# Top-k attention: masks of dropped keys moved from VectorE to ScalarE, their tails to GpSimd, and the maximum added in one matmul pass

## What was changed

ScalarE makes the mask as `relu(STEEP * thr - STEEP * y)`, which is 0 for a kept key and large and positive for a dropped one; TensorE subtracts it by a negated identity, `fall_b`. GpSimd computes `edge = STEEP * thr` and the mask's tails. The row maximum is rounded to bf16 once and added in one pass instead of a high and a low part. In ScalarE's step the mask comes after `take_heads` and before the counts; in GpSimd's step the tails come first. VectorE's `choose` signals that a group is decided.

```diff
-NEG = -1.0e30
+NEG = -1.0e15
+STEEP = 2.0 ** 60
...
+                pool.affine_select(out=T.fall_b[:, :], in_=T.fall_b[:, :], compare_op=ALU.not_equal, fill=-1.0, base=0,
                                    pattern=[[-1, P]], channel_multiplier=1).then_inc(s_const, 1)
...
             def across_tail(g):
...
-                pe.matmul(out, mt[:, q, :, :].rearrange("p u c -> p (u c)"), T.ident_b[:, :], start=False, stop=False,
-                          skip_group_check=True)
-                pe.matmul(out, nl[:, q, :, :].rearrange("p u c -> p (u c)"), T.ident_b[:, :], start=False, stop=True,
+                pe.matmul(out, mt[:, q, :, :].rearrange("p u c -> p (u c)"), T.fall_b[:, :], start=False, stop=True,
                           skip_group_check=True).then_inc(s_tl, 1)
...
             def across(g, us):
...
-                        pe.matmul(out[:, j * P:(j + 1) * P], mb[:, q, u, j * P:(j + 1) * P], T.ident_b[:, :],
+                        pe.matmul(out[:, j * P:(j + 1) * P], mb[:, q, u, j * P:(j + 1) * P], T.fall_b[:, :],
                                   start=False, stop=False, skip_group_check=True)
                     every = T.ident_b[:, :].unsqueeze(1).to_broadcast([P, t + 1, P])
-                    pe.matmul(out, nh[:, q, u:u + 1].to_broadcast([P, P]), every, start=False, stop=False,
-                              skip_group_check=True)
-                    pe.matmul(out, nl[:, q, u, 0:1].to_broadcast([P, P]), every, start=False, stop=True,
+                    pe.matmul(out, nh[:, q, u:u + 1].to_broadcast([P, P]), every, start=False, stop=True,
                               skip_group_check=True).then_inc(s_st, 1)
...
+            def mask(g):
+                q, wd = g % 2, width(g)
+                if g >= 2:
+                    act.wait_ge(s_tl, g - 1)
+                    act.wait_ge(s_mt, g - 1)
+                act.wait_ge(s_chosen, g + 1)
+                act.wait_ge(s_edge, g + 1)
+                for u in range(GH):
+                    act.activation(mb[:, q, u, 0:wd], y[:, g % YR, u, 0:wd], ACT.Relu, bias=edge[:, q, u:u + 1],
+                                   scale=-STEEP).then_inc(s_mb, 1)
...
                     if mine(b, k - LAG - 1):
                         take_heads(k - LAG - 1)
+                    if mine(b, k - LAG):
+                        mask(k - LAG)
                     if mine(b, k - 1):
                         act.wait_ge(s_thr1, k)
...
-            def negate(g):
+            def lift_rows(g):
...
-                link(pool.tensor_scalar(nmax[:, q, :], ymax[:, g % YR, :], -1.0, None, ALU.mult))
-                link(pool.tensor_tensor(nmax[:, q, :], nmax[:, q, :], own_heads(shift[:, place_of(g)[1], :], g),
-                                        ALU.add))
-                link(pool.tensor_copy(nh[:, q, :], nmax[:, q, :]))
-                pool.tensor_tensor(nl[:, q, :, :], ...).then_inc(s_neg, 1)
+                link(pool.tensor_tensor(most[:, :], ymax[:, g % YR, :], own_heads(shift[:, place_of(g)[1], :], g),
+                                        ALU.subtract))
+                pool.tensor_scalar(nh[:, q, :], most[:, :], -1.0, None, ALU.mult).then_inc(s_lift, 1)
+
+            def mask_tails(g):
+                q, t = g % 2, place_of(g)[1]
+                if g >= 2:
+                    pool.wait_ge(s_tl, g - 1)
+                pool.wait_ge(s_lift, g + 1)
+                pool.wait_ge(s_mb, (g + 1) * GH)
+                pool.tensor_tensor(mt[:, q, :, :], mb[:, q, :, (t + 1) * P:(t + 1) * P + PRE],
+                                   nh[:, q, :].unsqueeze(2).to_broadcast([P, GH, PRE]), ALU.subtract).then_inc(s_mt, 1)
...
                 ins.then_inc(s_rank, 1)
+                pool.tensor_scalar(edge[:, q, :], thr[:, q, 0, :], STEEP, None, ALU.mult).then_inc(s_edge, 1)
...
                 for k in steps(b):
+                    if mine(b, k - LAG):
+                        mask_tails(k - LAG)
                     if mine(b, k - 3):
                         find_rank(k - 3)
...
             def choose(g):
                 q, wd = g % 2, width(g)
                 dve.wait_ge(s_flag, g + 1)
+                dve.wait_ge(s_edge, g + 1)
...
-                            dve.memset(thr[:, q, 0, u:u + 1], 0.1 * NEG)
+                            dve.memset(edge[:, q, u:u + 1], 0.1 * NEG * STEEP)
                             dve.drain()
+                dve.sem_inc(s_chosen, 1)
-
-            def mask(g, u):
-                q, wd = g % 2, width(g)
-                dve.tensor_scalar(mb[:, q, u, 0:wd], y[:, g % YR, u, 0:wd], thr[:, q, 0, u:u + 1], NEG, ALU.is_lt,
-                                  ALU.mult).then_inc(s_mb, 1)
-
-            def mask_tails(g):
...
                     if k - 1 in steps(b) and has_burst(b, k - 1):
                         exchange(b, k - 1)
-                    if mine(b, k - LAG):
-                        free_masks(k - LAG)
-                    for u in range(GH):
-                        if mine(b, k - LAG):
-                            mask(k - LAG, u)
-                    if mine(b, k - LAG):
-                        mask_tails(k - LAG)
```

More of the change, by code:

```diff
@@ L96, in place @@
     T.mask_b = sb("mask_b", [P, DIAG], BF16)
+    T.fall_b = sb("fall_b", [P, P], BF16)
     T.ps = ctx.enter_context(nc.psum_tensor("ps", [P, 8, 512], F32))
@@ L144, in _ @@
                 pool.memset(T.ident_b[:, :], 0.0).then_inc(s_zero, 1)
+                pool.memset(T.fall_b[:, :], 0.0).then_inc(s_zero, 1)
                 pool.memset(T.half[:, :], -0.5).then_inc(s_zero, 1)
@@ L148, in _ @@
                     pool.memset(T.iota16[:, e:e + 1], float(e)).then_inc(s_zero, 1)
-                pool.wait_ge(s_zero, 6 + DEPTH)
+                pool.wait_ge(s_zero, 7 + DEPTH)
                 pool.affine_select(out=T.ident[:, :], in_=T.ident[:, :], compare_op=ALU.not_equal, fill=1.0, base=0,
@@ L153, in _ @@
                 pool.affine_select(out=T.ident_b[:, :], in_=T.ident_b[:, :], compare_op=ALU.not_equal, fill=1.0, base=0,
+                                   pattern=[[-1, P]], channel_multiplier=1).then_inc(s_const, 1)
+                pool.affine_select(out=T.fall_b[:, :], in_=T.fall_b[:, :], compare_op=ALU.not_equal, fill=-1.0, base=0,
                                    pattern=[[-1, P]], channel_multiplier=1).then_inc(s_const, 1)
@@ L166, in _ @@
                                    channel_multiplier=1).then_inc(s_const, 1)
-                pool.wait_ge(s_const, 6)
+                pool.wait_ge(s_const, 7)
                 pool.affine_select(out=blocks, in_=blocks, compare_op=ALU.is_ge, fill=0.0, base=SLOT - 1,
                                    pattern=[[SLOT, HPT], [0, SLOT]], channel_multiplier=-1).then_inc(s_const, 1)
-                pool.wait_ge(s_const, 7)
+                pool.wait_ge(s_const, 8)
             @block.vector
@@ L1086, in attention @@
         ymax = sb("ymax", [P, YR, GH])
+        mt = sb("mt", [P, 2, GH, PRE], BF16)
+        most = sb("most", [P, GH])
         nh = sb("nh", [P, 2, GH], BF16)
-        nl = sb("nl", [P, 2, GH, PRE], BF16)
-        mt = sb("mt", [P, 2, GH, PRE], BF16)
-        nmax = sb("nmax", [P, 2, GH])
+        edge = sb("edge", [P, 2, GH])
         k_end = sb("k_end", [P, KT, TPB, GH, PRE])
@@ L1141, in attention @@
         s_y = sem("y")
-        s_neg = sem("neg")
+        s_lift = sem("lift")
         s_c0 = sem("c0")
@@ L1153, in attention @@
         s_mt = sem("mt")
+        s_edge = sem("edge")
+        s_chosen = sem("chosen")
         s_st = sem("st")
@@ L1357, in across_tail @@
                 pe.wait_ge(s_mt, g + 1)
-                pe.wait_ge(s_neg, g + 1)
+                pe.wait_ge(s_lift, g + 1)
                 if g:
@@ L1696, in negate @@
                     pool.wait_ge(s_st, (g - 1) * GH)
-                    pool.wait_ge(s_tl, g - 1)
                 pool.wait_ge(s_y, (g + 1) * GH)
@@ L1700, in negate @@
                     pool.wait_ge(s_top, apart_count(g))
-                link(pool.tensor_scalar(nmax[:, q, :], ymax[:, g % YR, :], -1.0, None, ALU.mult))
-                link(pool.tensor_tensor(nmax[:, q, :], nmax[:, q, :], own_heads(shift[:, place_of(g)[1], :], g),
-                                        ALU.add))
-                link(pool.tensor_copy(nh[:, q, :], nmax[:, q, :]))
-                pool.tensor_tensor(nl[:, q, :, :], nmax[:, q, :].unsqueeze(2).to_broadcast([P, GH, PRE]),
-                                   nh[:, q, :].unsqueeze(2).to_broadcast([P, GH, PRE]), ALU.subtract).then_inc(s_neg, 1)
+                link(pool.tensor_tensor(most[:, :], ymax[:, g % YR, :], own_heads(shift[:, place_of(g)[1], :], g),
[9 more added lines that the diff above has]
+                                   nh[:, q, :].unsqueeze(2).to_broadcast([P, GH, PRE]), ALU.subtract).then_inc(s_mt, 1)
             def find_rank(g):
@@ L1757, in _ @@
                     if mine(b, k - 3):
-                        negate(k - 3)
+                        lift_rows(k - 3)
```

(2 more changed lines are left out.)

## The computation

```
scores = jnp.einsum('bhqd,bhkd->bhqk', q, k) / HEAD_DIM ** 0.5
scores = jnp.where(_causal_mask(S, Sk)[None, None], NEG_INF, scores)
topk_vals, topk_idx = jax.lax.top_k(scores, K)
masked = jnp.full_like(scores, NEG_INF).at[bi, hi, si, topk_idx].set(topk_vals)
attn = jax.nn.softmax(masked, axis=-1)
out = jnp.einsum('bhqk,bhkd->bhqd', attn, v)
```

## The kernel as it stood

| | before |
|---|---|
| time, median of 3 runs | 1029.09 us (1027.58 to 1029.96) |
| profiled execution: its own time / its span | 1030.5 us / 1028.7 us |
| TensorE busy (matmul / weight load) | 791.1 us (77%) / 481.5 us (47%) |
| VectorE busy | 613.7 us (60%) |
| ScalarE busy | 448.1 us (44%) |
| GpSimd busy | 390.5 us (38%) |
| granted TensorE clock, mean | 0.849 of full speed |

### One profiled run, no edit

One profiled execution on the slowest core, in us unless ns is written; L12 is line 12 of the kernel. 1 busy time (PEld: TensorE's weight loads), 2 busy tenths in 40 slices (PEclk: granted clock), 3 DMA queues, 4 the chain that ended last, 5 costly groups with the idle time before them and its releaser, 6 DMA issues. The chain is left out here.

```text
span 1028.7 us, 14469 instructions
## 1 busy us (share of the span) xinstructions
PE 791.1 (77%) x4292; PEld 481.5 (47%) x4292; DVE 613.7 (60%) x1855; ACT 448.1 (44%) x1242; POOL 390.5 (38%) x1169
## 2 busy tenths in 40 slices
PE   0867777589978778559559787885588997978898
PEld 0345425454736334235337554742244545656546
DVE  1636355543323596889989723328868799872233
ACT  0412242123223767557537432247477756742230
POOL 1123122314000566437628710027365766761040
PEclk9969798879989887779869968887676889976899
DMA  9000000000000000000000000000000000000000
GB/s 314 0 1 0 1 0 1 1 0 1 1 0 3 1 2 1 1 1 3 1 2 3 2 2 0 4 0 1 1 2 2 3 2 2 13 12 1 1 1 20
DMA packets 7116, 10.39 MB, mean 10 GB/s; under 512 B 1216, under 2 KB 5952, under 8 KB 7008
## 3 DMA queue, kind: packets, MB, share of 16 engines
q1 hardware_dynamic: 7008, 9.23, 2.6%
HBM read 8.13 MB, written 1.05 MB: 9 GB/s over the span
## 5 line engine op out<-in xcount | busy, mean ns | idle before, releaser
L1548 ACT ACTIVATE a_junk<-a_y,a_thr 128x516 bf16<-128x516 f32 (+3 forms) x384 | 211.1, 555 | 27.3 <-DVE a_y L1809 25.7
L1322 PE MATMUL ps<-a_kT,a_qT 32*128 32x260 f32 (+3 forms) x256 | 62.0, 546 | 85.4 <-DVE a_y L1809 83.8
L1809 DVE TENSOR_SCALAR_CACHE_REDUCE a_y<-ps,a_shift 128x260 f32<-128x260 f32 (+3 forms) x128 | 66.8, 550 | 76.7 <-PE ps L1325 53.8
L1570 ACT ACTIVATE a_prT<-ps 128x256 f32<-128x256 f32 (+3 forms) x128 | 53.7, 437 | 83.6 <-PE ps L1388 82.8
L844 POOL TENSOR_TENSOR f_aT<-f_aT,f_wT 128x512 f32<-128x512 f32 x32 | 41.4, 1302 | 127.9 <-ACT f_aT L831 127.9
L770 PE MATMUL ps<-f_tm,b1l 128*128 128x512 f32 x128 | 74.8, 698 | 13.8 <-ACT f_aT L831 13.8
L1548 ACT ACTIVATION_READ_ACCUMULATOR a_junk<-a_y,a_thr 128x1 f32 x384 | 73.4, 191 | 0.0
L1322 PEld LDWEIGHTS ps<-a_kT,a_qT 32*128 32x128 f32 x256 | 23.3, 205 | 104.3 <-DVE a_y L1809 89.1
L761 PE MATMUL ps<-xnT,w 128*128 128x512 f32 x128 | 70.9, 688 | 0.6 <-ACT f_aT L831 0.6
L778 PE MATMUL ps<-f_aT,w2a 128*128 128x512 f32 x128 | 67.8, 686 | 4.1 <-ACT f_aT L831 4.1
L1847 DVE SCALAR_TENSOR_TENSOR a_below<-a_y,a_thr 128x260 f32<-128x260 f32 (+3 forms) x128 | 65.8, 554 | 0.0
(11 more groups left out here) (281 smaller groups left out, 1700.0 us busy)
## 6 DMA issues: line engine op xcount, KB each, us to landing
w2a<-in_w2a SPq DMA_DIRECT2D x1, 1536.0 KB, 13.8
w_in<-in_w_in SPq DMA_DIRECT2D x1, 1288.0 KB, 9.1
x<-in_x SPq DMA_DIRECT2D x1, 1024.0 KB, 5.4
w<-in_w SPq DMA_DIRECT2D x1, 1024.0 KB, 11.6
out<-x SPq DMA_DIRECT2D x8, 128.0 KB, 1.7
w_out<-in_w_out SPq DMA_DIRECT2D x1, 512.0 KB, 10.1
b1l<-in_b1l SPq DMA_DIRECT2D x1, 512.0 KB, 12.3
wq<-in_wq SPq DMA_DIRECT2D x1, 512.0 KB, 9.0
```

Source lines behind the costliest of these rows:

```text
L1322: pe.matmul(banks(g, u), qT[own, mq, t * P:(t + 1) * P], kT[own, half, 0:top], start=True, stop=False, skip_group_check=True)
L1548: act.activation(junk[:, u % 2, 0:width(g)], y[:, g % YR, u, 0:width(g)], ACT.Sign, bias=bias(u), scale=-1.0, accum_out=out[:, g % 2, u:u ...
L1809: dve.tensor_scalar(y[:, g % YR, u, 0:scored(g)], banks(g, u), shift[:, t, h:h + 1], None, ALU.add, ALU.max, accum_out=ymax[:, g % YR, u:u ...
```

## Expected

VectorE was taken to set most of the attention loops' pace. Its 48 us removed would, if all counted, end the kernel at 981 us; about half was expected, 25 us off, so 1004 us, range 980 to 1032 us.

## Measured

Change in run time: +0.91%.

| | before | after |
|---|---|---|
| time, median of 5 executions on one chip | 1029.96 us (1027.58 to 1030.24) | 1037.28 us (1034.86 to 1042.95) |
| profiled execution / its span | 1030.5 / 1028.7 us | 1042.95 / 1041.2 us |
| granted TensorE clock, mean of the profiled execution | 0.849 | 0.823 |

The ratio is 1.0091, with a 95% interval of 1.0055 to 1.0127: the changed kernel is 7.3 us slower. It lies outside the predicted range, on the other side of the time before. Disturbed executions are left out of every comparison here: two of the kernel before beside the experiments, two with the sixth score slot, one with the masks back on VectorE, and one of the single pass alone (1029.6 us at a granted clock of 0.822).

What follows compares the result with a forecast made beforehand.

Steps and rivals of the forecast that it cites:

- VectorE sets most of the pace: In the two attention loops, VectorE is busy 390 of 455 us (86%), ScalarE 287, so VectorE sets most of the pace.
- 48 us off VectorE: In the loops, 128 masks (42.2 us) and the tails of 32 groups (5.6 us) leave VectorE, 48 us together.
- About half of it shortens the loops: Of the 48 us taken from VectorE, about half shortens the two loops: 25 us off, 1004 us.
- 71 us on ScalarE fit in its idle time: In the loops, 128 rectified differences add 71 us to ScalarE, then 358 of 455 us busy, within its idle time.
- The mask starts only after VectorE's choice: In the loops, ScalarE's mask must follow VectorE's choice for its group; a reason for only half the gain, not priced.
- GpSimd's tails now stand before its rank search: In GpSimd's order, the tails come ahead of the rank search; a reason for only half the gain, not priced.
- The tail's wait pays some back: ScalarE's 44 us wait for the tail's matmuls, which waited for the masks, is partly paid back; no gain size given.
- One pass per head off TensorE, about 40 us: On TensorE, the pass for the maximum's low part goes: 351 ns at 384 columns, about 40 us over 128 heads.
- The slow rival: ScalarE's order (mask, counts, exponentials, flags, VectorE's choice) outlasts VectorE's work: 71 us exposed against 48 saved, 1052 us; slower 0.20.

## Afterwards

### Why the prediction was wrong

The change took 1037.28 us against 1029.96 before (ratio 1.0091, 1.0055 to 1.0127), where 1004 us was forecast, with 0.20 as the chance of slower.

The main cause is that the change joins a part that gains and a part that loses more. Leaving out the second matmul pass alone made the kernel 15.4 us faster (1013.63 us). Moving the masks to ScalarE and their tails to GpSimd, with both passes kept, made it 17.8 us slower (1046.84 against 1029.01 us). The two add up to +2.4 us, and together they gave +7.3; within the intervals, some 3 to 5 us to either side for each, that difference is not shown to be more than noise. In the profiled executions the two attention loops, taken from the first to the last flags of each batch, went from 452.9 us to 439.0 with the single pass alone, to 461.9 with the moved work alone and to 452.4 with both, so the gain of 25 us that was forecast for the loops did not come. What made the kernel slower, and not only no faster, lies outside the loops: of the 12.5 us by which its profiled execution is longer than that of the kernel before, the stretch between the loops gave 9.2 (77.1 to 86.3 us), at a granted clock of 0.71 instead of 0.81. The cause of that is open.

Point by point:

- **"VectorE sets most of the pace."** It was 86% busy in the windows that the prediction used and 82% from first to last flags, and the forecast let half of its work set the loops' length. What the runs show is a round of engines that wait for each other, in which VectorE's share is not the whole. With the pass gone and VectorE's work unchanged the loops fell from 452.9 to 439.0 us; with the change, and 44.4 us less work on VectorE in them, they took 452.4 us. Counted by steps, from one group's flags to the next, VectorE was idle for less than 1.5 us in 13 of 30 before, and in four with the change, where ScalarE was so in nine. The high share said that VectorE was near the limit in many steps, not that its work was the limit.
- **"48 us off VectorE."** Right as a size: it was busy 47.3 us less (613.7 to 566.4).
- **"About half of it shortens the loops."** This is the step that failed: the loops kept their length, 452.9 to 452.4 us. VectorE lost 48 us of work and waited 48.7 us for ScalarE's masks instead, since a score is written into the slot, one of five, whose mask is made in the same step. The slot is only where the wait shows: with a sixth one this wait fell to 0.7 us, the wait for TensorE's scores rose from 37.2 to 69.9 us, and the loops stayed at 455.7 us.
- **"71 us on ScalarE fit in its idle time."** The masks took 61.6 us of busy time, 558 ns each, a little less than estimated. Over the loops they fit: ScalarE was busy 327.1 of 452.4 us. But its idle time is not where the masks come: in one step of 11.22 us it was idle for less than 1 us while VectorE stood 2.28 us waiting for its masks, and in ScalarE's order the masks stand ahead of its next counts. With each mask cut to four columns (290 ns instead of 558) the loops became 18.5 us shorter and the kernel took 1022.96 us; with two of four heads' masks back on VectorE it took 1025.42 us. The masks' time on ScalarE is therefore a large part of the pace of the changed kernel; whether by its load or by how late a mask is ready is not parted.
- **"The mask starts only after VectorE's choice."** The prediction named it among what would eat half of the gain. ScalarE stood 41.1 us, in five waits of up to 13.0, ahead of a mask for that choice. What it cost was not measured by itself; before, ScalarE stood 25.7 us for VectorE's scores ahead of a count, a wait that is gone.
- **"GpSimd's tails now stand before its rank search"**, the instructions that find a group's exact threshold. It was named beside that and given no price; it had one. With all masks back on VectorE, and with the single pass and the tails on GpSimd, the loops took 449.7 us, where the single pass alone gave 439.0: 10.7 us, of which 8.7 in the first batch. There the end of the loop also ran at a lower granted clock (0.84 against 0.90), so a part of it can be the clock's. At like granted clocks (0.841 to 0.843 and 0.845 to 0.846) the whole times differ by about as much, 1023.1 to 1024.3 against 1012.6 to 1014.2 us. The timeline shows how: a 0.22 us instruction that waits for an older group's masks stands ahead of the rank search, which starts 3.55 us after the count it needs, and 0.24 us after it where the tails are on VectorE. ScalarE's wait for GpSimd's thresholds, which stand behind the same instruction, was 14.7 us against 0.2. This run also holds the small operation that makes `edge` on GpSimd and the waits that go with it, and these were not timed alone; so what is not the clock's belongs to them together, and the timeline makes the tails the likely share.
- **"The tail's wait pays some back."** Right as a wait: ScalarE's wait for the tail's matmuls fell from 51.6 to 18.2 us. What that bought was not measured by itself; the loops did not become shorter.
- **"One pass per head off TensorE, about 40 us."** Its size was right (the remaining pass is 344 ns in the mean, 41.5 us for 128), but the sum gave it nothing, and no reason for that: the same prediction says that VectorE's idle time is mainly the wait for TensorE's scores. Without the pass this wait fell from 53.8 to 43.7 us, the one ahead of the exponentials from 82.8 to 74.8, and the kernel gained 15.4 us; with the moved work in place the pass was worth 9.6 (1046.84 to 1037.28).
- **The slow rival, ScalarE's closed loop at 1052 us.** Right in its direction, and in part in its mechanism: in nine of 30 steps ScalarE was idle for less than 1.5 us, in none before. It was too large in size: it exposed all 71 us, and left out the pass that was removed. With the second pass kept, the kernel took 1046.84 us.

The Trainium skill, page "Perfetto Trace Analysis", section "Optimizing Scalar/DVE Operations", states that with a saturated VectorE it may make sense to offload work to ScalarE or GpSimd. In this case, with VectorE at 82 to 86%, a whole move gained nothing in the loops. Sharing the masks between both engines gained 11.9 us on the whole move (1025.42 us), but the single pass with all masks and tails left on VectorE was faster still (1013.63 us). The page "ScalarE: Activation LUTs" of the Trainium skill, section "What ACT_TABLE_LOAD costs", states that an activation's cost per element is the same whatever the function. The trace agrees: a rectified mask and a sign count of 516 columns both took about 0.72 us.

Open is a part outside the loops. Between the two loops the change needs 86.3 us instead of 77.1, of which TensorE is busy 73.8 instead of 65.0, with seven matmuls fewer and at a mean granted clock of 0.71 instead of 0.81. The removed pass is not the reason: alone it kept 0.845 over the execution and 77.9 us there, and with the second pass back beside the moved masks the stretch took 84.7 us at 0.72. The moved masks are not shown to be the reason either. With two of four heads moved it was 85.9 us at 0.71, and with the masks back on VectorE 76.2 at 0.81; but with all masks moved, a sixth score slot and the masks first in ScalarE's step it was 77.5 at 0.79, and in the kernel before with a sixth score slot, whose masks are VectorE's, 80.8 at 0.75. Why the clock falls there, and in some executions of one kernel, was not settled.

### What to carry to other kernels

Before work is moved off an engine that is busy most of the time, ask what that engine will wait for next. The receiver's other work, here the counts and the rank search, can move back by all that is put ahead of it, waits included: the rank search stood 3.55 us behind tails that it does not need. Put an instruction that needs another engine's fresh result behind the work that others wait for, however short it is. And price each part of a change by itself: the part that looked like a side effect, a shorter chain of matmuls ahead of the exponentials, was worth 15.4 us alone.

### What was not expected of the hardware

The same program ran at two levels of mean granted clock. With the masks back on VectorE, executions at 0.841 to 0.843 took 1023.1 to 1024.3 us and executions at 0.812 to 0.821 took 1033.4 to 1038.4 us, about 1% apart, while the kernel before stayed between 0.840 and 0.861. A change of 7 us can be hidden, or made, by it; comparing lengths of stretches with their clocks beside them keeps the two apart.

In the changed kernel, from 664 to 684 us, TensorE was busy for 20.00 of 20.00 us at a granted clock of 0.50, its 1.2 GHz level. It had been busy 8.88 of the ten us from 644, at a clock of 1.00, and 7.61 of the next ten, at 0.84. The Trainium skill, page "TensorE: Matmul & The Clock Gate", Part 1, states that the default state is the throttled one and that activity releases the throttle. In this stretch the half level stood for 20 us in which TensorE was never idle in the records, whose matmul ends are modelled, so here the measurement decides: a TensorE that is busy by the profile is no sign of a full clock.
